# Four reorderings in a two-layer gated attention and expert kernel: a score step between value products, centring and rounding on other engines and steps, another bank, an earlier gate

**Trace summary.** One profiled execution on the slowest core, in us unless ns is written; L12 is line 12 of the kernel. 1 busy time (PEld: TensorE's weight loads), 2 busy tenths in 40 slices (PEclk: granted clock), 3 DMA queues, 4 the chain that ended last, 5 costly groups with the idle time before them and its releaser, 6 DMA issues.

```text
span 332.8 us, 5493 instructions
## 1 busy us (share of the span) xinstructions
PE 320.4 (96%) x1714; PEld 263.4 (79%) x1714; DVE 241.6 (73%) x637; ACT 208.5 (63%) x379; POOL 213.6 (64%) x189
## 2 busy tenths in 40 slices
PE   8989999998998998999999999999999999999995
PEld 7778977787877986887788887788887878888883
DVE  4789788988996775665975666885666786666664
ACT  3697668656878864755565755556666555555553
POOL 4588598998899807665654665663665564666661
PEclk9999999999999999999999999999999999999999
DMA  7400272100000008000025000008100007300000
GB/s 241 183 1 3 79 262 94 65 2 0 2 1 2 0 29 265 4 0 3 0 89 209 32 0 0 0 14 273 40 0 0 0 0 213 114 2 0 2 0 33
DMA packets 8936, 18.77 MB, mean 56 GB/s; under 512 B 1139, under 2 KB 1620, under 8 KB 8916
## 3 DMA queue, kind: packets, MB, share of 16 engines
q1 hardware_dynamic: 8484, 17.87, 16.2%
q10 hardware_dynamic: 432, 0.66, 0.5%
HBM read 17.40 MB, written 1.11 MB: 56 GB/s over the span
## 4 chain that ended last, share of the span: by engine, by line
PE 69%; DVE 16%; POOL 5%; ACT 4%; issue 3%; DMA 2%; DVEq 0%; POOLq 0%; ACTq 0%
PE bank L1218 13%; PE bank L1220 13%; PE bank L1219 13%; PE bank L1587 7%; PE bank L1589 6%; PE bank L1588 6%; DVE smax L916 2%; DVE act_lo L1019 2%; DVE ssum L929 2%; DVE stats L818 2%; PE bank L1318 1%; DVE X L891 1%; POOL arena L429 1%; POOL arena L424 1%; DVE xt_lo L908 1%
## 5 line engine op out<-in xcount | busy, mean ns | idle before, releaser
L1042 DVE TENSOR_TENSOR bank<-arena,bank 128x512 f32<-128x512 f32 x95 | 66.0, 694 | 62.0 <-POOL arena L499 60.4
L662 ACT ACTIVATE arena<-bank 128x512 f32<-128x512 f32 x95 | 56.8, 598 | 60.6 <-PE bank L1220 60.2
L499 POOL TENSOR_TENSOR arena<-arena 128x512 f32<-128x512 f32 (+1 forms) x47 | 60.8, 1293 | 43.3 <-ACT arena L662 43.3
L1218 PE MATMUL bank<-xt_hi,ewh 128*128 (+2 forms) x193 | 76.7, 397 | 0.0
L1220 PE MATMUL bank<-xt_hi,ewl 128*128 (+2 forms) x193 | 75.4, 391 | 0.0
L1219 PE MATMUL bank<-xt_lo,ewh 128*128 (+2 forms) x193 | 74.9, 388 | 0.0
L731 ACT ACTIVATE act_hi<-bank 128x512 fp32r<-128x512 f32 x95 | 56.9, 599 | 13.7 <-DVE bank L1042 8.9
L1194 DVE TENSOR_TENSOR act_lo<-bank,act_hi 128x512 fp32r<-128x512 f32 x95 | 64.9, 683 | 0.4
L1220 PEld LDWEIGHTS bank<-xt_hi,ewl 128*128 128x128 f32 x193 | 36.2, 188 | 8.2
L1219 PEld LDWEIGHTS bank<-xt_lo,ewh 128*128 128x128 f32 x193 | 36.3, 188 | 7.6
L1218 PEld LDWEIGHTS bank<-xt_hi,ewh 128*128 128x128 f32 x193 | 36.3, 188 | 7.2
(11 more groups left out here) (187 smaller groups left out, 568.4 us busy)
## 6 DMA issues: line engine op xcount, KB each, us to landing
arena<-gate_scratch SPq DMA_DIRECT2D x16, 256.0 KB, 6.4
ew_raw<-ew_dram SPq DMA_DIRECT2D x4, 576.0 KB, 3.8
arena<-ew_dram SPq DMA_DIRECT2D x4, 576.0 KB, 4.7
g_hi<-gate_scratch SPq DMA_DIRECT2D x8, 256.0 KB, 3.4
g_lo<-gate_scratch SPq DMA_DIRECT2D x8, 256.0 KB, 4.8
vw<-gate_scratch SPq DMA_DIRECT2D x4, 256.0 KB, 5.6
X<-x_dram SPq DMA_DIRECT2D x3, 256.0 KB, 4.9
out_dram<-X SPq DMA_DIRECT2D x3, 256.0 KB, 2.0
```

Of the source, the lines that this page charges most:

```text
L499: nc.gpsimd.tensor_tensor(silu[0:rows, r, :], silu[0:rows, r, :], wb[n][0:rows, :], ALU.mult).then_inc(silu_gated, 1)
L662: nc.scalar.activation(silu[:, j % 3, :], hbank(j)[:], ACT.Silu).then_inc(silu_done, 1)
L1042: nc.vector.tensor_tensor(vbank(j)[:], silu[:, j % 3, :], vbank(j)[:], ALU.mult).then_inc(act_done, 1)
L1218: nc.tensor.matmul(out_, h, mh, start=True, stop=False)
```

**Old kernel.**

| | before |
|---|---|
| time, median of 3 runs | 334.88 us (334.73 to 336.25) |
| time of the profiled execution | 334.62 us |
| span of the profiled execution | 332.8 us |
| TensorE (PE) matmul busy | 320.4 us, 96% |
| VectorE (DVE) busy | 241.6 us, 73% |
| GpSimd (POOL) busy | 213.6 us, 64% |
| ScalarE (ACT) busy | 208.5 us, 63% |
| chain that ended last | PE 69%, DVE 16%, POOL 5%, ACT 4%, issue 3%, DMA 2% |

**Reference program.**

```python
x = x + tanh(g_xattn[0]) * L0_xattn(layernorm(x), ctx)     # 8 heads of 64, 32 keys
x = x + tanh(g_ffn[0])   * L0_ffn(layernorm(x))            # logits = xs @ Wg; top two; relu(xs @ w1) @ w2
x = x + tanh(g_xattn[1]) * L1_xattn(layernorm(x), ctx)     # 16 heads of 8, 32 keys, mask
x = x + tanh(g_ffn[1])   * L1_ffn(layernorm(x))            # top four of 8: sum of w_e * W3(silu(W1 x) * W2 x), and a shared one
# x: (4, 512, 128) float32, ctx: (4, 32, 96) float32
```

**Patch.** Four things. The scores of step 2 of the first attention are issued between the two halves of the value products instead of behind both, and ScalarE's copy of the third unit's transposed tokens moves behind the value and key copies. In that attention the rounding of the first feed-forward's weights goes from step 3 to steps 5 and 6, tanh from step 3 to step 1, one norm's statistics from step 1's end to its middle, and the centring of the second query weights from VectorE to ScalarE (VectorE keeps the sum, earlier). The last unit's value product in the second attention goes to BANK[5] rather than AUX, no longer waits for the first feed-forward's gate weights, and is copied out a step earlier. The expert gate of the first unit (logits, their copy and transposition, exponential, selection) and the split before it move one step ahead in the second attention; its weights' transposition stays.

```diff
-        STATS_AT = ({1: 2, 3: 3}, {5: 2 * UNITS + 2, 6: 2 * UNITS + 3, 8: 2 * UNITS + 4})
+        STATS_AT = ({3: 3}, {5: 2 * UNITS + 2, 6: 2 * UNITS + 3, 8: 2 * UNITS + 4})
...
-        TAIL_GLT, TAIL_GLT_SB, TAIL_GL, TAIL_EXP, TAIL_WT = 15, 16, 16, 17, 18
-        TAIL_GATES = {17: (0, 1, 2), 18: (3, 4, 5, 6, 7, 8)}
+        TAIL_GLT, TAIL_GLT_SB, TAIL_GL, TAIL_EXP, TAIL_WT = 14, 15, 15, 16, 18
+        TAIL_GATES = {16: (0, 1, 2), 17: (3, 4, 5, 6, 7, 8)}
+        LOW_AT = (XT_AT[0], {4: 2 * UNITS + 2, 8: 2 * UNITS + 3, 13: 2 * UNITS + 4})
...
+        ROUND0_AT = 5, 6
@@ ScalarE
             def round_high(n):
                 act_e.wait_ge(in_ew[n], 16)
-                if n == 0:
...
+            def round_first(part):
+                act_e.wait_ge(in_ew[0], 16)
+                if part == 0:
                     nc.scalar.activation(ff0h[:, W20:WG0], raw[0][:, W20:WG0], ACT.Copy)
+                else:
                     nc.scalar.activation(ff0h[:, WG1:], raw[0][:, WG1:FF0COLS], ACT.Copy).then_inc(raw_rounded, 1)
...
+            def centre_wq1():
+                c = float(HEAD_DIM[1]) ** -0.5
+                act_e.wait_ge(w_step, 2)
+                nc.scalar.activation(wsum1[:, 1:2], wsum1[:, 0:1], ACT.Copy, scale=-c / D).then_inc(wq1_mean, 1)
+                act_e.wait_ge(wq1_mean, 1)
+                nc.scalar.activation(wq1c[:], wq1_sb, ACT.Identity, scale=c, bias=wsum1[:, 1:2]).then_inc(wq1_c, 1)
@@ ScalarE, attention
                         if i == 0 and s == 1:
                             transposed_high(1)
+                            centre_wq1()
+                            act_e.wait_ge(in_small, 48)
+                            nc.scalar.activation(tg[:], gains, ACT.Tanh).then_inc(tanh_done, 1)
...
+                    if i == 1 and s == VW_AT + 1:
+                        ffn_tail(UNITS - 1, 2)
                     t = s - LAG_PT
...
-                        if s in XT_AT[0]:
+                        if s in XT_AT[0] and s != 2:
                             transposed_high(XT_AT[0][s])
...
+                            transposed_high(XT_AT[0][s])
-                        if s == 3:
-                            act_e.wait_ge(in_small, 48)
-                            nc.scalar.activation(tg[:], gains, ACT.Tanh).then_inc(tanh_done, 1)
-                        if s == 3:
-                            round_high(0)
+                        if s in ROUND0_AT:
+                            round_first(ROUND0_AT.index(s))
...
-                    if i == 1 and s == VW_AT + 2:
-                        ffn_tail(UNITS - 1, 2)
@@ VectorE
-            def centre_wq1():
+            def sum_wq1():
                 dve.wait_ge(in_square, 16)
                 nc.vector.reduce_sum(wsum1[:, 0:1], wq1_sb, AX.X).then_inc(w_step, 1)
-                dve.wait_ge(w_step, 2)
-                nc.vector.tensor_scalar(wsum1[:, 1:2], wsum1[:, 0:1], 1.0 / D, None, ALU.mult).then_inc(w_step, 1)
-                dve.wait_ge(w_step, 3)
-                nc.vector.tensor_scalar(wq1c[:], wq1_sb, wsum1[:, 1:2], float(HEAD_DIM[1]) ** -0.5, ALU.subtract,
-                                        ALU.mult).then_inc(wq1_c, 1)
...
                     if i == 0 and s == 1:
                         transposed_low(1)
+                        norm_stats(2)
...
-                    if s - 2 * i in XT_AT[i]:
-                        transposed_low(XT_AT[i][s - 2 * i])
+                    if s in LOW_AT[i]:
+                        transposed_low(LOW_AT[i][s])
...
-                        if s == 5:
-                            centre_wq1()
...
             for part, blocks in enumerate(G0_PARTS):
+                if part == 1:
+                    sum_wq1()
@@ TensorE
-                    if s < STEPS[i] and (i == 0 and s != 3 or i == 1 and s >= EARLY):
+                    if s < STEPS[i] and (i == 0 and s not in (2, 3) or i == 1 and s >= EARLY):
                         scores(i, s)
...
-                        pe.wait_ge(vw_sb[1], UNITS - 1)
+                        pe.wait_ge(vw_sb[1], UNITS - 1 + t)
...
-                        if i == 1 and (at, u) == (0, UNITS - 1):
-                            pe.wait_ge(vw_sb[1], UNITS)
...
             def make_vw1(u):
                 pe.wait_ge(kvb_done, 2 * u + 2)
-                if u < UNITS - 1:
-                    pe.wait_ge(g_lo[1], u + 1)
-                else:
-                    pe.wait_ge(gate_step, UNITS * TOP_STEPS)
-                bank = BANK[5] if u < UNITS - 1 else AUX
+                pe.wait_ge(g_lo[1], u + 1)
...
                     make_vw0(0)
+                    scores(0, 2)
                     make_vw0(1)
...
                 if s == TAIL_GLT:
+                    pe.wait_ge(gate_step, UNITS * TOP_STEPS)
                     gate_logits_t(0, AUX)
```

More of the change, by code:

```diff
@@ L195, in flamingo_kernel @@
         consts, eps_set = sem("consts"), sem("eps_set")
-        wq0_c, wq1_c, w_step, cmat_done = sem("wq0_centred"), sem("wq1_centred"), sem("w_step"), sem("cmat_done")
+        wq0_c, wq1_c, wq1_mean = sem("wq0_centred"), sem("wq1_centred"), sem("wq1_mean")
+        w_step, cmat_done = sem("w_step"), sem("cmat_done")
         w1_ps, w1_hi, w1_lo = sem("w1_ps"), sem("w1_hi_done"), sem("w1_lo_done")
@@ L518, in round_high @@
                 act_e.wait_ge(in_ew[n], 16)
-                if n == 0:
+                nc.scalar.activation(ewh[:, (n - 1) * PER_LOAD:n * PER_LOAD, :],
+                                     raw[RAW_OF[n]][:, 0:PER_LOAD * CCOLS].rearrange("p (c n) -> p c n", c=PER_LOAD),
+                                     ACT.Copy).then_inc(raw_rounded, 1)
+            def round_first(part):
+                act_e.wait_ge(in_ew[0], 16)
+                if part == 0:
                     nc.scalar.activation(ff0h[:, W20:WG0], raw[0][:, W20:WG0], ACT.Copy)
+                else:
                     nc.scalar.activation(ff0h[:, WG1:], raw[0][:, WG1:FF0COLS], ACT.Copy).then_inc(raw_rounded, 1)
-                else:
-                    nc.scalar.activation(ewh[:, (n - 1) * PER_LOAD:n * PER_LOAD, :],
-                                         raw[RAW_OF[n]][:, 0:PER_LOAD * CCOLS].rearrange("p (c n) -> p c n", c=PER_LOAD),
-                                         ACT.Copy).then_inc(raw_rounded, 1)
             def normalise(tiles):
@@ L676, in ffn_tail @@
                     act_e.wait_ge(vw_ps[1], u + 1)
-                    bank = AUX if u == UNITS - 1 else BANK[5]
-                    nc.scalar.activation(VW[1][:, 4 * u:4 * u + 4, :], bank[:].rearrange("p (c n) -> p c n", c=4),
+                    nc.scalar.activation(VW[1][:, 4 * u:4 * u + 4, :], BANK[5][:].rearrange("p (c n) -> p c n", c=4),
                                          ACT.Copy).then_inc(vw_sb[1], 1)
@@ L1428, in make_vw1 @@
                 pe.wait_ge(kvb_done, 2 * u + 2)
-                if u < UNITS - 1:
-                    pe.wait_ge(g_lo[1], u + 1)
-                else:
-                    pe.wait_ge(gate_step, UNITS * TOP_STEPS)
-                bank = BANK[5] if u < UNITS - 1 else AUX
+                pe.wait_ge(g_lo[1], u + 1)
                 for c in range(4):
-                    last = nc.tensor.matmul(bank[:, c * ROWS:(c + 1) * ROWS], VB[:, u, c * ROWS:(c + 1) * ROWS],
+                    last = nc.tensor.matmul(BANK[5][:, c * ROWS:(c + 1) * ROWS], VB[:, u, c * ROWS:(c + 1) * ROWS],
                                             wo1_sb, start=True, stop=True)
```

**Outcome.** About level: a run takes 0.46% less time than it did.

| | before | after |
|---|---|---|
| time, median of 20 runs each on the same chips | 336.00 us (334.73 to 337.99) | 334.31 us (333.11 to 336.48) |
| ratio, 95% interval | | 0.9954 (0.9939 to 0.9969) |
| profiled execution: time, span | 334.62, 332.8 us | 333.83, 332.0 us |
| first score matmul of the first attention begins | 9.57 us | 9.77 us |
| from there to the end of the span | 323.23 us | 322.23 us |

The changed kernel is faster by 0.46%, about 1.5 us. What lies ahead of this matmul differs from trace to trace: it begins between 9.08 and 9.87 us.

The account below looks back on a forecast made before the run. The experts, from about 121 us to the end, hold TensorE, so only their start could move; the first attention was held by hand-overs. Gains of 1.9 + 0.3 - 0.5 = 1.7 us gave 333.1 us, range 331.7 to 334.6.

Parts of the forecast that it names:

- the three terms: First attention 1.9 us gained, last unit's value product 0.3 us gained, earlier gate step 0.5 us lost; sum 1.7 us.
- The first attention: Held by hand-overs, not TensorE: third step's scores ready about 1.6 us sooner, with centring and rounding moved, 1.9 us together.
- The centring on VectorE: First attention: its last operation, 1.09 us, lies on the chain; moving it to ScalarE's idle time keeps VectorE from limiting next.
- The value product: Last unit, second attention: 0.61 us of TensorE waiting for gate weights goes; GpSimd close behind, so 0.3 us counted.
- The earlier gate: Second attention: logits' matmuls, 0.78 us, stand before the last score step; VectorE's gate work starts later, a 0.5 us loss.
- The way in which the time could have ended on the other side: ScalarE overloaded: first attention keeps only 0.5 us, waiting for the gate's subtraction starts experts 1.3 us later; 335.4 us.

**Why the prediction was right in its sum and partly wrong in its reasons.**

The prediction was 333.1 us from a start of 334.88, a gain of 1.7 us (334.88 less 1.7 is 333.2, a slip that changes nothing). Measured were 334.31 us against 336.00, a ratio of 0.9954 (0.9939 to 0.9969), or 1.5 us. The range of 331.7 to 334.6 us held the time, and a change within 0.5% had been given a chance of 0.46.

That the sum came so close is in part luck. In the traces the three terms, forecast at 1.9 + 0.3 - 0.5 = 1.7 us, came out at 1.68 + 0.34 - 0.81 = 1.21, and 1.00 was left at the end; the times show 0.5 us more than that, and no trace places it. The absolute time was missed by 1.2 us, mostly since the kernel before took 336.00 us in the comparison and not 334.88.

The main cause of the gain is that GpSimd's waits in the first attention's softmax went away: those before its subtractions fell from 2.46 to 0.33 us, and short pauses of under 0.2 us each took a little back. Counted from the first score matmul, GpSimd's split of the feed-forward's weights behind that attention began 1.68 us sooner, and the work behind it kept this lead until the last scores of the second attention.

1. **The first attention, forecast at 1.9 us, gave 1.68 us.** It was right that the third step's scores would come about 1.6 us sooner (1.58), and that GpSimd, at two operations of 1.05 us a step, sets how much of it can be kept. It told the gain as that of this one wait, and gave the centring's and the rounding's moves beside it no price of their own. With the scores' move alone the lead at the split was -0.05 us: GpSimd's waits before subtractions added up to 2.45 us instead of 2.46, now spread over steps three, four, five and seven. With the other moves of this attention alone (centring, tanh, rounding, statistics and the token copy) it was 0.76 us, and with all 1.68. Taken out singly from the full set, the scores' move costs 0.92 us, the centring's move 0.62 and the moves of tanh and rounding 0.35. Each frees a different step of the same pipeline: third, seventh, fifth. The weak step of the forecast is the one that took an engine's wait of 1.7 us as nearly that much gain, without walking the order of ScalarE's work behind it. That walk was possible: in the trace of before, tanh (20.52 us) and two roundings (20.61, 21.13) stand ahead of the fifth score copy (21.33).
2. **The centring on VectorE** was read rightly as a link of the chain. Putting it back on VectorE cost 0.62 us and not its 1.4 us of work, as ScalarE's copy of the seventh step's scores was itself not ready much sooner: in the changed kernel VectorE stands idle for 0.74 us at that place.
3. **The value product, forecast at 0.3 us, gave 0.34 us** (0.32 when changed alone). TensorE lost its 0.61 us of waiting; GpSimd had only 0.30 us to win.
4. **The earlier gate, forecast as a loss of 0.5 us, lost 0.8 us.** The mechanism was right: the logits' matmuls take 0.78 us of TensorE just ahead of the last scores, and what follows (maxima, subtraction, exponential, sums, the gate on VectorE, the weights' transfer) is one chain with no slack. The size was set too low: of the 0.78 us only 0.5 were charged, and none was absorbed. ScalarE's wait for the scores grew by 0.77 us, from 0.56 to 1.33. With the gate put back, the lead at the end was 1.81 us instead of 1.00, and the ratio to the kernel before 0.9913 (0.9889 to 0.9937) instead of 0.9954: the change is better without this part.
5. **The way in which the time could have ended on the other side** was priced at 335.4 us and rested on ScalarE: centring and tanh would leave only 0.5 us of the first attention's gain, and it would wait for the gate before it copies the last probabilities. The first attention kept 1.68 us. The wait is there, 2.12 us, but in a run with the logits back behind the last scores and that wait left in (2.13 us), nothing was lost: 1.38 us of lead before it and 1.38 after.

What stays open. Between the gate weights and the end, traces lose 0 to 0.25 us of lead (the changed kernel goes from 1.23 to 1.00, the one with only the first attention's smaller moves from 0.75 to 0.50). Most of this lies between ScalarE's copy-out of the gate weights and GpSimd's first multiplication by them, a stretch that holds their transfer through memory: 5.32 us before, 5.44 in the changed kernel, 5.55 with the first attention's smaller moves alone, 5.29 with the bank alone. Why it differs, no run shows.

The timed ratios are too wide to confirm parts of 0.3 us, and one of them disagrees with its trace: with the first attention's smaller moves alone the times were 0.4% to 0.9% shorter, the trace 0.50 us, or 0.15%. So the parts rest on one trace each, and the size of the whole on the times.

That ScalarE's copy of the third unit's tokens has to follow the value and key copies was read from rows and not tried by itself: it stood for 1.51 us ahead of them and 0.43 us behind them, and GpSimd's fourth subtraction, 0.45 us sooner with the scores' move alone, came 1.21 us sooner in the changed kernel. Neither was the move of the norm's statistics tried by itself, nor tanh apart from the rounding.

**What to carry to other kernels.**

In a softmax pipeline over several engines, an engine's wait in one step is an upper bound of the gain, not the gain: walk the program order of every engine for the next few steps, and move what stands there in the same change, since one part alone can give nothing (-0.05 us here) and the set 1.68 us. Side work on TensorE that goes one step earlier can land ahead of matmuls that the pipeline waits for, and then costs its own length, here 0.78 us; before giving a helper an earlier slot, check whether its consumer is waiting for it at all, as here the gate waited for the last sums and not for the logits.

**What the runs showed of the hardware.**

The centring's last operation, 128x128 in float32 with a scalar per row, took 1.09 us on VectorE, where a reduction of the same 128x128 took 0.23 us; on ScalarE it took 0.40 us. In all four traces that have it on VectorE it begins 0.04 us behind a GpSimd operation of about 1.05 us (27.06 behind 27.02 in the kernel before, 27.41 behind 27.37, 27.16 behind 27.12, 26.20 behind 26.16) and ends 0.08 to 0.09 us behind that operation's end. It looks as if it waited for GpSimd; no run isolated this. The Trainium skill, page "SBUF — State Buffer", section "Who interferes with whom", says that VectorE in a two-port mode, which `tensor_scalar` can enter, and GpSimd exclude each other for a whole instruction, whoever issues first, and that ScalarE never waits there. The traces agree with it: 1.09 us beside GpSimd, ending with GpSimd's operation, against 0.40 us on ScalarE. In which mode the operation ran, no trace shows.

TensorE's granted clock can halve in the middle of a run. In the profiled execution of the kernel with the scores' move alone, the windows of one microsecond show it (columns: window, its length, busy time of TensorE, its weight loads, VectorE, ScalarE and GpSimd, granted clock, DMA share, GB/s):

```profile
48.00:49.00 1.00, 0.88 (x8) 0.79 (x8) 1.00 (x2) 1.00 (x3) 0.99 (x2) 1.00 0.64 88
49.00:50.00 1.00, 0.73 (x5) 0.76 (x6) 1.00 (x4) 0.41 (x1) 1.00 (x2) 0.79 0.70 272
50.00:51.00 1.00, 1.00 (x6) 1.00 (x6) 0.93 (x8) 0.00 (x0) 1.00 (x1) 0.50 0.57 230
...
53.00:54.00 1.00, 1.00 (x6) 0.83 (x5) 0.92 (x7) 0.12 (x1) 1.00 (x2) 1.00 0.88 350
```

The same stretch of the kernel before, which kept its full clock:

```profile
47.70:48.70 1.00, 0.83 (x8) 0.74 (x7) 1.00 (x3) 1.00 (x3) 1.00 (x2) 1.00 0.55 74
48.70:49.70 1.00, 0.78 (x7) 0.81 (x8) 1.00 (x5) 0.36 (x1) 1.00 (x1) 1.00 0.80 290
```

The clock was at 0.50, that is 1.2 of 2.4 GHz, from 50 to 53 us, after two microseconds in which TensorE was busy for 0.88 and 0.73 of the time. In the kernel before it was busy for 0.83 and 0.78 there and the clock stayed at 1.00, so these busy shares do not tell the two apart. The execution with the lower clock took 336.19 us where that kernel's lowest was 334.54, and between the split of the feed-forward's weights and the start of the second attention it lost 1.2 us against the kernel before.

A lower clock goes with longer times, but it is not the only cause of the groups of times 1.2 us apart. In the sets timed beside the experiments, 25 of 36 executions of the kernel before had a mean clock of 0.995 or less; of the changed kernel's 20 it was 3. Yet with the bank alone changed, times of 334.39, 334.42 and 334.58 us and times of 335.61, 335.87 and 335.98 us all have a mean clock of 1.00. What parts those is open.
